# Attention scores: the four heads' equal products next to each other, and three pairs of banks in turn

### Which function is being tuned?

```python
def attn(x, Wq, Wk, Wv, Wo, bo):                      # B, N, D = 8, 512, 512; H = 16; HD = 32
    q, k, v = heads(x @ Wq.T), heads(x @ Wk.T), heads(x @ Wv.T)
    q, k = rope(q), rope(k)
    scores = einsum('bhqd,bhkd->bhqk', q, k) / HD + where(i >= j, 0, -10000)
    return merge(softmax(scores) @ v) @ Wo.T + bo
def xattn(kv, q, ...):                                # kv: 8 x 120 x 512
    scores = where(j <= i, einsum('bhqd,bhkd->bhqk', qh, kh) * HD ** -0.5, -inf)
    return merge(softmax(scores) @ vh) @ Wo.T + bo
x = layernorm(x + attn(x, ...))
x = layernorm(x + xattn(ctx, x, ...))
x = layernorm(x + ffn(x, ...))                        # MLP, and experts chosen by top-8 of top-8 keys
```

### Which lines change?

In the first pass the two functions for one pair are merged into one, in which the loop over token tiles is outside and the loop over the four heads inside; the wait for the maxima of the step before is one wait for both pairs. In the second pass the loops over spans and heads are exchanged in the same way, the pairs of banks go round over `S[0]`, `S[1]` and `T`, and one wait for the first exponential of the step before replaces the two waits. The masks, the products themselves and their number stay.

```diff
@@ -300,6 +300,10 @@
                 return out_banks[2 * (1 - h) + i]
             return S[h][:, i]
 
+        def turned_pair(d, h):
+
+            return (S[0], S[1], T)[(PAIRS * d + h) % 3]
+
         def max_count(a, h):
 
             return sum(MAX_COUNTS[:a]) + MAX_COUNTS[a] // PAIRS * (h + 1)
@@ -446,58 +450,41 @@
                 if h == 1:
                     last.then_inc(proj_done, 1)
 
-            def scores_of_pair(b, a, h):
+            def scores_for_max(b, a):
 
                 c, kind = step_of(a)
-                if a == 0:
-                    if h == 0 and not earlier(b):
-                        pe.wait_ge(const_ready, 1)
-                    if h == 0 and earlier(b):
-                        pe.wait_ge(acc_taken, at(b, TT, 0))
-                elif a < SELF_STEPS:
-                    pe.wait_ge(nmax_ready, at(b, MAXIMA, max_count(a - 1, h)))
-                if a < SELF_STEPS and kind == 0 and h == 0:
+                if a == 0 and not earlier(b):
+                    pe.wait_ge(const_ready, 1)
+                if a == 0 and earlier(b):
+                    pe.wait_ge(acc_taken, at(b, TT, 0))
+                if a < SELF_STEPS and kind == 0:
                     pe.wait_ge(rope_ready, at(b, 8, 2 * c + 2))
+                if a == SELF_STEPS:
+                    pe.wait_ge(k2_ready, at(b, 1, 1))
                 if a >= SELF_STEPS:
-                    if c == 0 and h == 0:
-                        pe.wait_ge(k2_ready, at(b, 1, 1))
-                    if h == 0:
-                        pe.wait_ge(q2_ready, at(b, CC, c + 1 if c == 0 else CC))
-                    if c >= 2:
-                        pe.wait_ge(nmax_ready, at(b, MAXIMA, max_count(a - 2, h)))
-                for i in range(2):
-                    r = 64 * h + 32 * i
-                    bank = score_bank(a, h, i)
-                    if a >= SELF_STEPS:
-                        for t in range(TT):
-                            mm(bank[:, t * LKV:(t + 1) * LKV], lhsT=qT[r:r + 32, c, t * P:(t + 1) * P],
-                               rhs=k2T[r:r + 32, c, :], start=(t == 0), stop=False)
-                        continue
+                    pe.wait_ge(q2_ready, at(b, CC, c + 1 if c == 0 else CC))
+                if 0 < a < SELF_STEPS:
+                    pe.wait_ge(nmax_ready, at(b, MAXIMA, max_count(a - 1, PAIRS - 1)))
+                if a >= SELF_STEPS + 2:
+                    pe.wait_ge(nmax_ready, at(b, MAXIMA, max_count(a - 2, PAIRS - 1)))
+                heads = [(h, i, 64 * h + 32 * i, score_bank(a, h, i)) for h in range(PAIRS) for i in range(2)]
+                if a < SELF_STEPS:
                     spans, _ = max_spans(kind)
-                    for t, lo, hi in spans:
-                        mm(bank[:, lo:hi], lhsT=qT[r:r + 32, c, t * P:(t + 1) * P], rhs=kT[r:r + 32, c, 0:(t + 1) * P],
-                           start=(lo == 0), stop=False)
-
-            def mask_pair(b, a, h):
-
-                c, kind = step_of(a)
-                for i in range(2):
-                    bank = score_bank(a, h, i)
-                    if a >= SELF_STEPS:
+                else:
+                    spans = [(t, t * LKV, (t + 1) * LKV) for t in range(TT)]
+                for t, lo, hi in spans:
+                    for h, i, r, bank in heads:
+                        keys_ = kT[r:r + 32, c, 0:hi - lo] if a < SELF_STEPS else k2T[r:r + 32, c, :]
+                        mm(bank[:, lo:hi], lhsT=qT[r:r + 32, c, t * P:(t + 1) * P], rhs=keys_, start=(lo == 0), stop=False)
+                for h, i, r, bank in heads:
+                    if a < SELF_STEPS:
+                        for t, lo, hi in spans:
+                            last = mm(bank[:, hi - P:hi], lhsT=identh[:, :], rhs=maskh[:, :], start=False,
+                                      stop=(hi == spans[-1][2]))
+                    else:
                         last = mm(bank[:, 0:LKV], lhsT=hugeb[:, :], rhs=maskb[:, :], start=False, stop=True)
-                        continue
-                    spans, _ = max_spans(kind)
-                    for t, lo, hi in spans:
-                        last = mm(bank[:, hi - P:hi], lhsT=identh[:, :], rhs=maskh[:, :], start=False,
-                                  stop=(hi == spans[-1][2]))
-                last.then_inc(a_done, 1)
-
-            def scores_for_max(b, a):
-
-                for h in range(PAIRS):
-                    scores_of_pair(b, a, h)
-                for h in range(PAIRS):
-                    mask_pair(b, a, h)
+                    if i == 1:
+                        last.then_inc(a_done, 1)
 
             def turn_maxima(b, n):
 
@@ -515,30 +502,27 @@
                     pe.wait_ge(nmt_ready, at(b, 2, 1 if d == 0 else 2))
                 if d == SELF_STEPS:
                     pe.wait_ge(v2_ready, at(b, 1, 1))
-                for h in range(PAIRS):
-                    if d > 0:
-                        pe.wait_ge(p_ready, at(b, 2 * ATT_STEPS, 2 * (d - 1) + h + 1))
-                    for i in range(2):
-                        r = 64 * h + 32 * i
-                        spans = key_spans(kind)[0] if d < SELF_STEPS else [(0, 0, N)]
-                        for j, lo, hi in spans:
-                            mm(S[h][0:keys_, i, lo:hi], lhsT=pick[r:r + 32, c, 0:keys_],
-                               rhs=nmaxT[r:r + 32, N - (hi - lo):N], start=(lo == 0), stop=False)
-                    for i in range(2):
-                        r = 64 * h + 32 * i
-                        for j, lo, hi in spans:
-                            k = kT[r:r + 32, c, j * P:(j + 1) * P] if d < SELF_STEPS else k2T[r:r + 32, c, :]
-                            mm(S[h][0:keys_, i, lo:hi], lhsT=k, rhs=qT[r:r + 32, c, N - (hi - lo):N], start=False,
-                               stop=False)
-                for h in range(PAIRS):
-                    for i in range(2):
-                        for j, lo, hi in spans:
-                            if d < SELF_STEPS:
-                                last = mm(S[h][:, i, lo:lo + P], lhsT=maskh[:, :], rhs=identh[:, :], start=False,
-                                          stop=(j == spans[-1][0]))
-                            else:
-                                last = mm(S[h][0:LKV, i, 0:P], lhsT=maskb[:, :], rhs=hugeb[:, :], start=False, stop=True)
-                    last.then_inc(s_done, 1)
+                if d > 0:
+                    pe.wait_ge(p_ready, at(b, 2 * ATT_STEPS, max(1, 2 * d - 1)))
+                heads = [(h, i, 64 * h + 32 * i, turned_pair(d, h)) for h in range(PAIRS) for i in range(2)]
+                spans = key_spans(kind)[0] if d < SELF_STEPS else [(0, 0, N)]
+                for j, lo, hi in spans:
+                    for h, i, r, pair in heads:
+                        mm(pair[0:keys_, i, lo:hi], lhsT=pick[r:r + 32, c, 0:keys_], rhs=nmaxT[r:r + 32, N - (hi - lo):N],
+                           start=(lo == 0), stop=False)
+                for j, lo, hi in spans:
+                    for h, i, r, pair in heads:
+                        k = kT[r:r + 32, c, j * P:(j + 1) * P] if d < SELF_STEPS else k2T[r:r + 32, c, :]
+                        mm(pair[0:keys_, i, lo:hi], lhsT=k, rhs=qT[r:r + 32, c, N - (hi - lo):N], start=False, stop=False)
+                for h, i, r, pair in heads:
+                    for j, lo, hi in spans:
+                        if d < SELF_STEPS:
+                            last = mm(pair[:, i, lo:lo + P], lhsT=maskh[:, :], rhs=identh[:, :], start=False,
+                                      stop=(j == spans[-1][0]))
+                        else:
+                            last = mm(pair[0:LKV, i, 0:P], lhsT=maskb[:, :], rhs=hugeb[:, :], start=False, stop=True)
+                    if i == 1:
+                        last.then_inc(s_done, 1)
 
             def values(b, d):
 
@@ -771,7 +755,7 @@
                         act.wait_ge(pv_done, at(b, ATT_STEPS, d - 1))
                     keys_ = P if d < SELF_STEPS else LKV
                     width = key_spans(step_of(d)[1])[1] if d < SELF_STEPS else N
-                    nc.scalar.activation(probs[d % 2][0:keys_, h, :, 0:width], S[h][0:keys_, :, 0:width],
+                    nc.scalar.activation(probs[d % 2][0:keys_, h, :, 0:width], turned_pair(d, h)[0:keys_, :, 0:width],
                                          ACT.Exp).then_inc(p_ready, 1)
 
             def take_out(b, n):
```

### What does the profiler show before the change?

One profiled execution on the slowest core, in us unless ns is written; L12 is line 12 of the kernel. 1 busy time (PEld: TensorE's weight loads), 2 busy tenths in 40 slices (PEclk: granted clock), 3 DMA queues, 4 the chain that ended last, 5 costly groups with the idle time before them and its releaser, 6 DMA issues.

```text
span 3489.7 us, 48105 instructions
## 1 busy us (share of the span) xinstructions
PE 3204.6 (92%) x16128; PEld 1812.7 (52%) x16128; DVE 2749.7 (79%) x7327; ACT 629.3 (18%) x1033; POOL 1331.7 (38%) x1189
## 2 busy tenths in 40 slices
PE   7999999899999999899998999989989899898995
PEld 4664457544465435754456444564446644475432
DVE  4249886898868988699886998869887798878975
ACT  1321022200221013210132101321012200122011
POOL 3004542146422554126541264403634046331564
PEclk9999998999999999899998999989999899989998
DMA  4116643266423664137542474415734157332654
GB/s 148 40 38 195 223 134 113 79 193 224 127 90 117 194 210 122 60 118 227 184 122 75 132 261 139 126 63 164 264 128 130 55 179 254 120 116 77 190 164 123
DMA packets 214520, 498.61 MB, mean 143 GB/s; under 512 B 90000, under 2 KB 91408, under 8 KB 212208
## 3 DMA queue, kind: packets, MB, share of 16 engines
q0 software_dynamic: 150016, 281.21, 26.5%
q1 hardware_dynamic: 64240, 214.08, 17.7%
HBM read 734.14 MB, written 8.39 MB: 213 GB/s over the span
## 4 chain that ended last, share of the span: by engine, by line
PE 63%; DVE 28%; issue 3%; DMA 2%; ACT 2%; POOL 1%; SPq 0%; DVEq 0%; ACTq 0%; POOLq 0%
PE S L667 10%; PE OM L656 9%; PE T L656 8%; DVE y L1105 5%; PE T L412 4%; PE OM L419 4%; PE S L478 3%; DVE rowsG L1058 3%; PE OM L597 3%; DVE top1i L1013 3%; PE S L531 2%; PE OM L625 2%; PE T L625 2%; PE T L597 2%; PE S L473 2%
## 5 line engine op out<-in xcount | busy, mean ns | idle before, releaser
L1248 POOL DMA_INDIRECT rowsG<-table_dram,idx x1024 | 1130.3, 1104 | 1305.4 <-DVE y L1105 856.8
L1058 DVE CUSTOM_DVE_ANT_0 rowsG<-rowsG,x 128x512 f32<-128x512 f32 x1024 | 698.6, 728 | 85.5 <-DMA rowsG<-table_dram,idx 50.7
L1105 DVE SCALAR_TENSOR_TENSOR y<-rowsG,gvalid,y 128x512 f32<-128x512 f32 x944 | 715.2, 758 | 25.4
L667 PE MATMUL S<-ring,qT 128*128 128x512 f32 x1024 | 463.9, 596 | 33.4 <-DVE qT L1144 32.6
L656 PE MATMUL T<-actT,ring 128*128 128x512 f32 x1024 | 450.7, 593 | 0.0
L656 PE MATMUL OM<-actT,ring 128*128 128x512 f32 x1024 | 449.9, 592 | 0.0
L667 PEld LDWEIGHTS S<-ring,qT 128*128 128x128 f32 x1024 | 191.5, 190 | 291.2 <-issue 230.0
L656 PEld LDWEIGHTS OM<-actT,ring 128*128 128x128 f32 x1024 | 194.6, 190 | 244.9 <-issue 244.9
L656 PEld LDWEIGHTS T<-actT,ring 128*128 128x128 f32 x1024 | 193.9, 190 | 242.0 <-issue 241.1
L412 PE MATMUL T<-xT,ring 128*128 128x512 f32 x512 | 245.5, 630 | 14.6 <-DMA ring<-pieces_dram 14.6
L938 DVE TENSOR_REDUCE nmax<-S 128x2 f32<-128x1024 f32 (+3 forms) x256 | 196.0, 818 | 34.5 <-PE S L491 31.0
(11 more groups left out here) (179 smaller groups left out, 4278.3 us busy)
## 6 DMA issues: line engine op xcount, KB each, us to landing
ring<-pieces_dram SPq DMA_DIRECT2D x336, 512.0 KB, 4.5
rot<-actT SPq DMA_DIRECT2D x128, 128.0 KB, 2.1
rowsG<-table_dram,idx POOLq DMA_INDIRECT x1024, 4.7
xT<-x_feat_dram SPq DMA_DIRECT2D x8, 1024.0 KB, 8.6
xres<-x_tok_dram SPq DMA_DIRECT2D x8, 1024.0 KB, 11.9
out_dram<-y POOLq DMA_DIRECT2D x32, 256.0 KB, 2.7
ctxT<-ctx_feat_dram SPq DMA_DIRECT2D x8, 240.0 KB, 12.5
bo_all<-rows_dram SPq DMA_DIRECT2D x2, 256.0 KB, 5.5
```

The costliest lines, as they stand in the source:

```text
L667: last = mm(accs[t], lhsT=hid[k % 2][:, t * P:(t + 1) * P], rhs=w, start=(k == 0), stop=(k == CHUNKS - 1))
L1058: return v.tensor_tensor_reduce(out=rowsG[:, g % SLOTS, 0:D], in0=rowsG[:, g % SLOTS, 0:D], in1=x2[:, t, :], scale=1.0, scalar=0.0, op0=AL ...
L1105: ins = v.scalar_tensor_tensor(out=y3[:, t, :], in0=rowsG[:, g % SLOTS, D:EROW], scalar=gvalid[:, t, e:e + 1], in1=base, op0=ALU.mult, op1 ...
L1248: g.indirect_dma_start(out=rowsG[:, n % SLOTS, :], out_offset=None, in_=table, in_offset=bass.IndirectOffsetOnAxis(ap=idx[:, t, e:e + 1], ...
```

### How long did it take before?

| | before |
|---|---|
| time, median of 3 runs (lowest to highest) | 3492.22 us (3490.51 to 3496.76) |
| the profiled execution: its time, its span | 3491.45 us, 3489.7 us |
| mean granted TensorE clock | 0.946 |
| busy: TensorE (PE), VectorE (DVE), GpSimd (POOL), ScalarE (ACT) | 92%, 79%, 38%, 18% |
| chain that ended last: PE, DVE, issue, DMA | 63%, 28%, 3%, 2% |
| PE waiting for VectorE's reciprocal copies (L957), its maxima (L938) | 37.0 us in 16 waits, 24.6 us in 9 waits |

### Did it help?

Change in run time: -3.7%.

The changed kernel takes 3365.32 us (median of 4 runs, 3361.39 to 3366.53); the kernel before, run beside it, 3492.96 us. The ratio is 0.9632, with a 95% interval of 0.9615 to 0.9648: 128 us faster.

What follows compares the result with a forecast made beforehand. TensorE was taken to bound the kernel where the change acts, but not everywhere. Gains of 72 us in the cross-attention maxima and 17 and 4 us in self-attention, 93 us after rounding down for clock drops, gave 3403 us (3372 to 3462).

Steps and rivals of the forecast that it cites:

- The main cause: Cross-attention maxima: with all four heads beside each other, a step takes 1.0 to 1.7 us instead of 2.8 to 5.1.
- the length of that stage: Cross-attention maxima: 14.5 us with VectorE's reductions as the limit, a gain of 9 us a batch, 72 us in all.
- self-attention maxima: First pass of self-attention: VectorE's reductions follow its expert work without idle, so no gain was expected.
- sum of 93 us: Whole kernel: the total gain expected from the cross-attention maxima and self-attention's split steps, rounded down for clock drops.
- The self-attention terms: Self-attention split steps: about 1 us lost in each of four per batch; 17 us gained over seven batches, 4 in the first.
- The third pair of banks: Second pass: a third pair frees the wait of the second pair, worth almost nothing.
- The slower outcome: Scores bound by one weight load per record, merged wait idles VectorE 0.5 us in 96 self-attention steps: 3540 us; chance 0.06.

### Why the kernel became 128 us faster, and the forecast of 3403 us (3372 to 3462) was too careful

**The main cause was named, and is shown.** In the cross-attention maxima a head's four token tiles stood in sequence on the same 32 rows of TensorE. With this order alone put back, the changed kernel took 3458.1 us instead of 3365.3: 92.8 of the 128 us. Products on different rows overlap: the same 32 records take 1.17 us with the heads next to each other and 2.79 us with the heads apart, both at the high clock. The Trainium skill, "TensorEngine Tiling (Array Packing)", section "Key Properties", says that different tiles of the array can load weights and multiply in parallel; the 2.79 and 1.17 us agree. Banks are not the reason: with each successive product of a head in another bank, its records still started 0.112 us apart at the high clock, as they do when they all go to one bank.

**The step that failed is the length of that stage.** The forecast put it at 14.5 us instead of 23.4, so 72 us in all. It became 11.2 us in five batches and 12.2 or 12.3 in three, 94 us in all. The forecast had the right limit, VectorE's eight reductions (9.2 us); they ran back to back from 1378.20 to 1386.81 us of the trace, 8.6 us. Its error was to add 5.3 us around them, for the first scores, the splitting of the maxima and the value projection. Only 1.4 us of first scores and 1.2 us of splitting and turning are added; the value projection lies beneath the last reductions. The timeline of VectorE before the change shows what the 14.5 us amount to:

```profile
1005.10 2.22 DVE L933 TENSOR_REDUCE nmax<-S 128x8 f32<-128x960 f32 x2 [7.76 <-PE S L487]
1009.41 1.16 DVE L933 TENSOR_REDUCE nmax<-T 128x8 f32<-128x960 f32 x1 [2.10 <-PE T L487]
...
1014.93 2.22 DVE L933 TENSOR_REDUCE nmax<-S 128x8 f32<-128x960 f32 x2 [3.30 <-PE S L487]
1020.45 1.16 DVE L933 TENSOR_REDUCE nmax<-T 128x8 f32<-128x960 f32 x1 [3.29 <-PE T L487]
```

Without the idle times of 2.10, 3.30 and 3.29 us between the reductions, 23.4 us become 14.7; the first scores (3.0 us) and the end of the stage would still be as long as before. The forecast took its idle time from a row of four reductions with 11.1 us, which it called two batches; they are one batch (32 such reductions and 93.1 us in eight).

The stage is about 22 of the 38 us by which the forecast was short. The second pass of cross-attention (8.5 us) and the self-attention maxima (5 us) stood in it at nothing, and its sum of 93 us had been rounded down by 4 us for clock drops. The second pass of self-attention gave 1.6 us less than forecast, and 2 us in all were lost in the rest of the batches.

**A part of that stage's gain is the clock, for which the forecast had no term of its own.** It named the drop (32 records in 5.08 us instead of 2.79), but put no price on what the new order would do to it. Before, the granted clock went from 1.00 to 0.50 some 4.4 us into this stage and stayed there through all further scores, with TensorE never without a record; the mean was 0.64. After, it is 1.00 in the shorter stages and 0.86 in the three longer ones. The run with keys padded to 128 rows tells clock from overlap: its records start one by one, 0.112 us apart, each step takes 3.7 us instead of 2.79, and yet the clock stays at 1.00 and the stage is 18.8 us instead of the 21.8 to 25.0 us with the heads apart on 32 rows; the kernel took 3427.8 us, 30 us less than that one. Four steps of 3.7 us are 3.6 us more than four of 2.79, so as an estimate the drop cost 3.0 + 3.6 = 6.6 us in the shorter of these stages, over half of the 10.6 us that separate them from 11.2 us. The rest would be overlap at an unchanged clock. Such shares hold for one order of taking the two away: with the heads in turn a low clock costs little, since the three stages with a mean of 0.86 are only 1.0 us longer. What the clock goes by was not isolated further: padding changes the rows used and also the order.

**The self-attention terms held.** In the second pass (scores key by query) 4 us per batch were to be gained on TensorE in the four split steps, whose scores come in two spans per head, and only 2.4 of them to count where VectorE works on expert rows of the batch before. Measured: 4.2 us in the first batch, 2.2 in the others; a split step went from 2.76 us (928.25 to 931.01) to 1.75 us (1304.10 to 1305.85). The timeline of TensorE before the change:

```profile
928.25 0.39 PE L525 MATMUL S<-nmaxT,pick 32*128 32x128 bf16 x4
...
931.01 1.07 PE L558 MATMUL OM<-actT,vp 128*32 128x512 f32 x8
```

The limit is subtler than the forecast said. In ScalarE's program an expert activation that needs VectorE's result stands ahead of the next exponential. The timeline of ScalarE after the change:

```profile
1318.78 0.59 ACT L758 ACTIVATE vp<-T 128x512 f32<-128x512 f32 x1
1325.07 0.21 ACT L743 ACTIVATE act_out<-act_in 128x8 f32<-128x8 f32 x1 [5.70 <-DVE act_in L1057]
1325.23 1.94 ACT L758 ACTIVATE actT<-S 128x1024 f32<-128x1024 f32 x2
```

ScalarE idles 5.70 us for VectorE, the exponentials wait behind it, and TensorE waits 3.65 us for them; before, that wait was 1.95 us. A faster TensorE met VectorE there.

**The third pair of banks was misjudged.** The forecast called it worth almost nothing and gave no row for that. With the new order but two pairs of banks the kernel took 3384.8 us: the third pair is worth 19.5 us. Before, each pair had a wait of its own, and a split step could begin without one (the row at 928.25 us has no idle time before it). With all four heads in one step and two pairs, the step has to wait for both exponentials, and the same step then idles 1.00 us. The 8.5 us gained in the second pass of cross-attention, which the forecast did not have at all, go with this pair: 188.0 us over eight batches with two pairs, 175.7 with three, 184.2 before.

**The self-attention maxima** were to gain nothing; they gained 5 us in all. TensorE's waits for these maxima rose from 24.6 to 56.1 us, but VectorE sets the pace there, and its waits for TensorE fell from 31.0 to 25.2 us. The slower outcome that the forecast allowed for did not come: the merged wait brought VectorE no further idle time, and the scores are not bound by one weight load per record, since 1.17 us for 32 is 37 ns each.

### What carries over to other kernels?

Products that use a part of TensorE's rows should stand so that neighbours use different rows; the number of records and the busy time do not show whether they do, but the time of a row with many records, divided by their number, does. Look at the granted clock of each stage and not only at its mean over the kernel: here a stage with a full busy share ran at a mean of 0.64, and a reordering gave back more than the overlap alone. When the products of several units are put into one step, their waits merge as well, and the new order may need a further buffer: with two pairs of banks the second pass of cross-attention was slower than before the change. When a stage gets a new limit, add around it only what cannot run beneath it.

### What did the runs show of the hardware that was not expected?

The clock fell while TensorE had no gap between records: 0.50 in the stretch from 1007.06 us, with 2.45 of 2.45 us busy, after some 4.4 us of products on 32 rows in sequence; with 128-row products of the same number and width it stayed at 1.00 for 18.7 us. Products on 32 rows in sequence are not the only case: in three stages of the changed kernel, with the heads in turn, it fell as well (0.86 over the stage from 558.53 us), and there TensorE had idle times. Also, TensorE's records of a later head began before the last records of the head ahead of it had: in the changed kernel with the old order of the cross-attention products put back, a record into `OM` starts at 1415.81 us and one into `T`, which stands before it in the program, at 1415.92 us.

```profile
1414.72 1.36 PE L480 MATMUL T<-k2T,qT 32*128 32x120 f32 x13
1415.81 0.36 PE L480 MATMUL OM<-k2T,qT 32*128 32x120 f32 x1
1415.92 0.27 PE L480 MATMUL T<-k2T,qT 32*128 32x120 f32 x1
```
